# Reading the first heads' operands before the attention stage begins, and banded stores from ScalarE

**Trace summary.** The page is one execution under the profiler, slowest core; times in us unless marked ns, Lnnn a source line. Parts: engine busy times, 40 slices in busy tenths (PEclk is TensorE's granted clock), DMA queues, the critical chain, the costliest instruction groups (busy, mean ns, idle before and its releaser), DMA issues.

```text
span 2797.7 us, 46064 instructions
## 1 busy us (share of the span) xinstructions
PE 2035.0 (73%) x11644; PEld 1259.7 (45%) x11683; DVE 1820.1 (65%) x3801; ACT 1134.8 (41%) x2220; POOL 1032.4 (37%) x1010
## 2 busy tenths in 40 slices
PE   2659958579767799999996529926499999246772
PEld 1447734357634434444442329923144444135552
DVE  2945543745444589999995624438688988468782
ACT  1325523235424246666663114512155555114551
POOL 5200000300001446666663372444355555137134
PEclk9879979789988689999997569958699999658995
DMA  3565420655321712112113423313322222603332
GB/s 78 197 167 125 88 72 13 256 123 121 83 55 58 260 28 52 42 42 51 43 42 89 141 78 94 91 34 139 129 53 62 62 62 56 153 28 95 103 111 72
DMA packets 224511, 255.13 MB, mean 91 GB/s; under 512 B 30123, under 2 KB 153676, under 8 KB 223883
## 3 DMA queue, kind: packets, MB, share of 16 engines
q1 hardware_dynamic: 215148, 234.52, 29.9%
q0 software_dynamic: 9216, 18.89, 2.5%
HBM read 129.10 MB, written 123.37 MB: 90 GB/s over the span
## 4 chain that ended last, share of the span: by engine, by line
PE 39%; DVE 17%; issue 12%; DMA 11%; POOL 7%; SPq 6%; ACT 3%; DVEq 2%; POOLq 1%; ACTq 1%; PEldq 0%
DMA work<-work 5%; PE bank L1143 4%; PE bank L1224 4%; PE bank L1179 4%; PE bank L1217 4%; SPq L969 3%; PE bank L1199 3%; PE bank L2009 3%; DVE work L1389 3%; POOL rows_scr L1867 2%; DVE work L470 2%; PE bank L1607 2%; POOL work L662 2%; PE bank L1614 2%; DVE work L445 2%
## 5 line engine op out<-in xcount | busy, mean ns | idle before, releaser
L1286 ACT ACTIVATE work<-bank 128x1024 f32<-128x1024 f32 (+2 forms) x704 | 518.7, 741 | 500.2 <-PE bank L1179 233.3
L1389 DVE TENSOR_REDUCE work<-bank 128x1 f32<-128x512 f32 (+1 forms) x896 | 533.3, 628 | 75.2 <-PE bank L1143 56.5
L940 POOL TENSOR_TENSOR r_work<-work 128x1024 fp32r<-128x1024 f32 (+4 forms) x256 | 379.0, 1481 | 196.2 <-DVE r_work L940 105.7
L1143 PE MATMUL bank<-work 96*128 96x512 bf16 (+1 forms) x896 | 333.9, 377 | 52.0 <-DMA work<-v_scr 45.0
L940 DVE TENSOR_TENSOR r_work<-work 128x1024 fp32r<-128x1024 f32 (+3 forms) x256 | 296.4, 1158 | 20.6 <-ACT work L1286 19.3
L1179 PE MATMUL bank<-work 99*128 99x512 bf16 (+1 forms) x896 | 270.2, 363 | 21.7 <-DMA work<-work 21.1
L1217 PE MATMUL bank<-work 128*128 128x512 bf16 (+3 forms) x857 | 268.7, 373 | 4.1 <-ACT work L1300 0.6
L1386 DVE TENSOR_REDUCE work<-bank 96x4 f32<-96x512 f32 x192 | 131.7, 687 | 145.0 <-PE bank L1138 139.3
L1224 PE MATMUL bank<-r_work 128*128 128x512 f32 x512 | 212.6, 496 | 0.2 <-POOL r_work L940 0.2
L1876 POOL DMA_INDIRECT work<-made_scr,work x128 | 127.1, 993 | 224.8 <-DMA made_scr<-work 156.4
L662 POOL TENSOR_TENSOR work<-work 128x352 bf16<-128x352 f32 (+2 forms) x80 | 90.4, 1130 | 310.4 <-DVE work L789 310.4
(11 more groups left out here) (260 smaller groups left out, 4151.8 us busy)
## 6 DMA issues: line engine op xcount, KB each, us to landing
z_scr<-work SPq DMA_DIRECT2D x256, 64.0 KB
work<-k_stack SPq DMA_DIRECT2D x32, 444.0 KB
work<-q_stack SPq DMA_DIRECT2D x32, 432.0 KB
work<-rows_scr SPq DMA_DIRECT2D x108, 128.0 KB, 2.4
made_scr<-work SPq DMA_DIRECT2D x108, 128.0 KB
work<-q_stack SPq DMA_DIRECT2D x64, 192.0 KB
work<-k_stack SPq DMA_DIRECT2D x64, 192.0 KB
work<-z_scr SPq DMA_DIRECT2D x40, 256.0 KB, 6.3
```

The source lines that it names most:

```text
L940: eng.tensor_tensor(R["rest"][t % 4][:, lo:T], R["p"][t % 4][:, lo:T], R["high"][t % 4][:, lo:T], ALU.subtract).then_inc(S[name], 1)
L1143: last = pe.matmul(o[:, 0:w], R["q"][0:sr, j, t * P:(t + 1) * P], R["k"][0:sr, j, k0:k0 + w], start=True, stop=True)
L1286: act.activation(o, x, ACT.Exp, scale=SCALE).then_inc(S["exp"], 1)
L1389: ins = v.tensor_reduce(R["mh"][:, j % 4, t, k0 // CH:k0 // CH + 1], o[:, 0:w], AX_X, ALU.max)
```

**Starting point.**

| | us |
|---|---|
| median of 3 runs | 2804.89 |
| profiled execution, its own time | 2799.4 |
| span of its trace | 2797.7 |
| PE, DVE busy | 2035.0 (73%), 1820.1 (65%) |
| ACT, POOL busy | 1134.8 (41%), 1032.4 (37%) |
| z_scr<-work, SyncE's stores of sums, 64 KB each | x256 |
| work<-q_stack, work<-k_stack, banded loads of two heads | x32 each, 432 and 444 KB |
| work<-q_stack, work<-k_stack, loads of one head | x64 each, 192 and 192 KB |

**Reference program.**

```python
def _L0_tok_ref(...):                 # L = 2 layers, H = 8 heads of D = 16, T = 1024, batch 4
    x = tok_emb[tokens] + pos_emb[None, :, :]
    for l in range(L):
        h = layer_norm(x, ln1_g[l], ln1_b[l])
        # each query sees the keys within 16 positions of its own
        x = x + sliding_window_attn(h, attention_mask, Wq[l], Wk[l], Wv[l], Wo[l], bo[l])
        h = layer_norm(x, ln2_g[l], ln2_b[l])
        x = x + (jax.nn.relu(h @ W1[l] + b1[l]) @ W2[l] + b2[l])
    return x
...
    # _L0_attn_ref, full attention over the sequence
    scores = jnp.einsum('bhqc,bhkc->bhqk', q * scale, k)
    attn = jax.nn.softmax(scores, axis=-1)
    z = jnp.einsum('bhqk,bhkc->bhqc', attn, v).transpose(0, 2, 1, 3).reshape(b, l, c)
    z = z @ w_end + b_end
    return input_x + z
...
    # _L1_attn_ref, causal, q and k rotated, keys shared by pairs of heads
    att = jnp.einsum('bigph,bjgh->bgpij', q, k) / h ** 0.5
    att = jnp.where(causal, att, -jnp.inf)
    att = jax.nn.softmax(att, axis=-1)
    out = jnp.einsum('bgpij,bjgh->bgpih', att, v)
...
h = _L0_tok_ref(...)
h = h + _L0_attn_ref(_layernorm(h, axis=-1), ...)
h = h + _L0_ffn_ref(_layernorm(h, axis=-1), ...)      # 8 experts, top 2
h = h + _L1_attn_ref(_layernorm(h, axis=-1), ...)
h = h + _L1_ffn_ref(_layernorm(h, axis=-1), ...)      # 16 experts, top 2, and a shared one
return h
```

**Patch.** The projection stages take their buffers behind the place of the first slots (four in the banded and full modes, two in the causal one), and q, k and v of one slot now lie side by side. SyncE's part of the projection stage issues the loads of these first heads, and the constant rows of ones for them, itself. In the banded mode that is behind the last batch's stores and ahead of the wait for them; in the full mode heads 0 and 1 are read ahead of the last batch's stores and heads 2 and 3 behind them; in the causal mode heads 0 and 1 ahead of them. The attention stage loads only the other slots, all of them ahead of the first row. In the banded mode the stores of the sums are issued by ScalarE in place of SyncE, at the end of each head; and two fills of `vf` go from VectorE to GpSimd. Full and causal stores stay with SyncE.

```diff
@@ -108,13 +108,16 @@
         g["ahead"] = 1 if mode == "window" else 3
         g["evacs"] = {"window": 3, "full": 1, "causal": 2}[mode]
         g["slots"] = 2 * SLOTS if mode == "window" else SLOTS
+        g["early"] = {"window": 4, "full": 4, "causal": 2}[mode]
         g["late"], g["turn"] = mode == "full", {"window": 1, "full": 0, "causal": 6}[mode]
         g["fills"] = 2 if mode == "window" else 7 if g["packed"] else 1
         g["ones"] = 2 if mode == "window" else 1
+        g["ones_late"] = 0 if g["early"] == g["slots"] else g["ones"]
         before["calls"] += calls
         before["init"] += calls * g["fills"]
         before["ones"] += calls * g["ones"]
+        before["late"] += calls * g["ones_late"]
         before["stores"] += calls * (B // 2) * g["stores"]
         before["oev"] += calls * U * g["evacs"]
         before["z"] += calls * (U // 2) * len(g["z_parts"])
...
@@ -594,16 +597,20 @@
+        def slot_words(g):
+
+            return (g["nq"] + g["nk"]) // 2 + g["nt"] * HD
+
         def qkv_buffers(g):
-            take = area()
+            take = area(g["early"] * slot_words(g))
             r = dict()
-            r["h"] = take([2, 1184])
+            r["h"] = take([2, g["nk"]])
             r["f"] = take([3, CH])
             r["f2"] = take([3, CH]) if g["mode"] == "causal" else None
-            r["qp"] = [take([3, 1152], BF16) for _ in range(2)]
-            r["kp"] = [take([3, 1184], BF16) for _ in range(2)]
-            r["v"] = [take([H, 12, HD]) for _ in range(2)]
+            r["qp"] = [take([3, g["nq"]], BF16) for _ in range(2)]
+            r["kp"] = [take([3, g["nk"]], BF16) for _ in range(2)]
+            r["v"] = [take([H, g["nt"], HD]) for _ in range(2)]
             if g["mode"] == "causal":
                 r["cos"] = take([2, T])
                 r["sin"] = take([2, T])
@@ -801,7 +808,18 @@
                 sp.wait_ge(S["pads"], at(6 * (l + 1)))
                 settled(sp)
+            def early_heads(j0, j1):
+
+                if j0 == 0:
+                    wait_stored(sp, S, l, g, 1, 0)
+                    settled(sp)
+                    ones_in(sp, AT, g, 0, g["early"], AT["ones"])
+                for j in range(j0, j1, g["pair"]):
+                    load(sp, AT, g, 0, j)
+
             def body(i, p, more):
+                if p == 1 and not more and g["mode"] != "window":
+                    early_heads(0, 2)
                 b = 2 * i + p
                 n, stored = l * B + b, S[f"stored{p}"]
                 sp.wait_ge(S["q"], at(g["before"]["qk"] + n * n_qk(g) + len(g["q_chunks"])))
@@ -818,6 +836,7 @@
                              R["v"][p][:, :, 0:g["nt"], :].rearrange("p h t d -> p h (t d)")).then_inc(stored, 16)
             pairs(sp, body)
+            early_heads(0 if g["mode"] == "window" else 2, g["early"])
             for p in range(2):
                 wait_stored(sp, S, l, g, B // 2, p)
@@ -831,9 +850,11 @@
         def attn_buffers(g):
             take = area()
             r = dict()
-            r["q"] = take([g["slots"], g["nq"]], BF16)
-            r["k"] = take([g["slots"], g["nk"]], BF16)
-            r["vc"] = take([g["slots"], g["nt"], HD])
+            heads = take([g["slots"], slot_words(g)])
+            wq, wk = g["nq"] // 2, g["nk"] // 2
+            r["q"] = heads[:, :, 0:wq].bitcast(BF16)
+            r["k"] = heads[:, :, wq:wq + wk].bitcast(BF16)
+            r["vc"] = heads[:, :, wq + wk:].rearrange("p s (t d) -> p s t d", d=HD)
             if g["mode"] == "window":
                 r["vf"] = take([SLOTS, g["nt"], Z_ROWS])
                 r["p"] = [take([4 * g["qt"]]) for _ in range(3)]
...
@@ -940,27 +961,34 @@
             eng.tensor_tensor(R["rest"][t % 4][:, lo:T], R["p"][t % 4][:, lo:T], R["high"][t % 4][:, lo:T],
                               ALU.subtract).then_inc(S[name], 1)
+        def spread(rows, n):
+
+            return rows.unsqueeze(1).broadcast_to([rows.shape[0], n, rows.shape[1]])
+
+        def ones_in(sp, S, g, j0, j1, signal):
+
+            R = AB[g["mode"]]
+            for name, lo in (("q", STACK), ("k", g["score_rows"]))[0 if g["mode"] == "window" else 1:]:
+                sp.dma_start(R[name][lo:lo + 3, j0:j1, :], spread(k_ones[:, 0:R[name].shape[2]], j1 - j0)
+                             ).then_inc(signal, 16)
+
+        def load(sp, S, g, i, j):
+
+            R, n = AB[g["mode"]], g["pair"]
+            u, s = g["slots"] * i + j, load_sem(S, g, j)
+            for name, stack, width in (("q", q_stack, g["nq"]), ("k", k_stack, g["nk"])):
+                sp.dma_start(R[name][0:STACK, j:j + n, :],
+                             stack[bass.ds(u * HD, n * HD), :, 0:width].rearrange(
+                                 "(n d) s t -> (d s) n t", n=n)).then_inc(s, 16)
+            if g["mode"] == "window":
+                sp.dma_start(R["k"][STACK:STACK + 3, j:j + n, :],
+                             spread(k_mask[bass.ds(i, 1), :, 0:g["nk"]].rearrange("b r t -> (b r) t"), n)
+                             ).then_inc(s, 16)
+            sp.dma_start(R["vc"][:, j:j + n, :, :].rearrange("p n t d -> p n (t d)"),
+                         v_flat[bass.ds(u, n), :, 0:g["nt"] * HD].rearrange("u p x -> p u x")).then_inc(s, 16)
+
         def attn_sp(sp, S, l, g):
             R = AB[g["mode"]]
-
-            def load(i, j):
-
-                n = g["pair"]
-                u, s = g["slots"] * i + j, load_sem(S, g, j)
-                for name, stack, width in (("q", q_stack, g["nq"]), ("k", k_stack, g["nk"])):
-                    sp.dma_start(R[name][0:STACK, j:j + n, :],
-                                 stack[bass.ds(u * HD, n * HD), :, 0:width].rearrange(
-                                     "(n d) s t -> (d s) n t", n=n)).then_inc(s, 16)
-                if g["mode"] == "window":
-                    sp.dma_start(R["k"][STACK:STACK + 3, j:j + n, :],
-                                 spread(k_mask[bass.ds(i, 1), :, 0:g["nk"]].rearrange("b r t -> (b r) t"), n)
-                                 ).then_inc(s, 16)
-                sp.dma_start(R["vc"][:, j:j + n, :, :].rearrange("p n t d -> p n (t d)"),
-                             v_flat[bass.ds(u, n), :, 0:g["nt"] * HD].rearrange("u p x -> p u x")).then_inc(s, 16)
-
-            def spread(rows, n):
-
-                return rows.unsqueeze(1).broadcast_to([rows.shape[0], n, rows.shape[1]])
             def row(i, j):
                 s = slot_sem(S, "row", j)
@@ -970,6 +998,8 @@
                                  R["ap"][0:g["nt"], j % 4, x, 0:g["qt"]]).then_inc(s, 16)
             def store(i, j):
+                if g["mode"] == "window":
+                    return
                 u, s = g["slots"] * i + j, slot_sem(S, "z", j)
                 sp.wait_ge(S["oev"], at(g["before"]["oev"] + (l * U + u + 1) * g["evacs"]))
                 if g["packed"]:
@@ -990,25 +1020,20 @@
                     row(i + (j + 1) // g["slots"], (j + 1) % g["slots"])
                 store(i, j)
-            for name, lo in (("q", STACK), ("k", g["score_rows"]))[0 if g["mode"] == "window" else 1:]:
-                sp.dma_start(R[name][lo:lo + 3, :, :], spread(k_ones[:, 0:R[name].shape[2]], g["slots"])
-                             ).then_inc(S["ones"], 16)
-            load(0, 0)
-            if g["pair"] == 1:
-                load(0, 1)
-            load(0, 2)
+            if g["early"] < g["slots"]:
+                ones_in(sp, S, g, g["early"], g["slots"], S["late"])
+            for j in range(g["early"], g["slots"], g["pair"]):
+                load(sp, S, g, 0, j)
             row(0, 0)
             if not g["late"]:
                 row(0, 1)
-            for j in range(4 if g["pair"] == 2 else 3, g["slots"], g["pair"]):
-                load(0, j)
             n = g["slots"]
             with sp.Fori(0, U // n - 1) as i:
                 for j in range(n):
                     body(i, j, True, True)
                     if (j + 1) % g["pair"] == 0:
                         sp.wait_ge(S["pv"], at(step_no(g, l, i, j + 1, 0)))
-                        load(i + 1, j + 1 - g["pair"])
+                        load(sp, S, g, i + 1, j + 1 - g["pair"])
             for j in range(n):
                 body(U // n - 1, j, j < n - 2, j < n - 1)
             for x in range(2):
@@ -1099,6 +1124,9 @@
                     constant(wide[:, :, :, 2 * Z_ROWS:], 0.0)
             for j in range(2):
                 if g["mode"] == "window":
+                    if j == 0:
+                        pool.memset(R["vf"][:, :, :, HD:3 * HD], 0.0).then_inc(S["init_k"], 1)
+                        pool.memset(R["vf"][:, :, :, 3 * HD:], 1.0).then_inc(S["init_k"], 1)
                     values(0, j, True)
                 else:
                     value_rest(0, j)
@@ -1254,6 +1282,8 @@
                     turn_max(0, j)
             for t in range(g["ahead"]):
                 score_step(0, 0, t)
+            if g["ones_late"]:
```

(29 more changed lines are left out.)

**Estimate beforehand.** Cold loads at the attention stage starts and TensorE's waits for row transfers in the banded loop were taken as the cost. Savings of 8 + 3 + 4 + 14 = 29 us from 2804.89 gave 2776 us, range 2758 to 2795 us.

**After the run.** New time over old: 0.9888, so faster.

The changed kernel takes 2775.15 us (median of 4 runs, 2770.72 to 2777.63) beside 2803.88 us for the kernel before (4 runs, 2802.19 to 2806.61): 28.7 us less, a ratio of 0.9888 with a 95% interval of 0.9871 to 0.9906. The profiled execution took 2770.72 us, its trace spans 2769.0 us.

A forecast was written before the change was run, and what follows sets the result against it.

The forecast's parts named there:

- four terms of the sum: Savings at full start 8 us, causal start 3, banded starts 4, inside banded loop 14; together 29 us of 2804.89.
- Full stage: Start of full attention: heads 0 and 1 load ahead of the last batch's stores, saving 8 of the 9.12 us wait.
- Causal stage: Start of causal attention: the load of the first heads leaves the chain of waits, saving 3 of 3.31 us.
- Banded starts: Loads queue behind the last store, saving 3 of 7.94 us; first row transfer delayed; 2 us net per layer, 4 in all.
- Banded loop: Stores on ScalarE let loads issue about 1.1 us sooner, so rows land earlier; half of 28.3 us waits saved, 14 us.
- half of 28.3 us of row waits: Banded loop, both layers: TensorE's row waits of 28.3 us taken to halve, since transfers still share the DMA engines; 14 us.
- the 1 us of issue: Banded loop: ScalarE gains about 1 us of issue per head, said to fit as it is busy 2.9 of 5.3 us.
- The way to slower: First rows wait at banded starts and ScalarE delays exponentials; with 11 us gained elsewhere, 2832 us; chance of slower 0.05.
- 6 us a layer for the first rows: Slower case, each banded start: first rows wait behind four pair loads, +6 us a layer.
- 0.4 us of delay by ScalarE in each of 64 heads: Slower case, banded loop: ScalarE's store issue delays an exponential on TensorE's path by 0.4 us per head, +26 us.

**Why the prediction was right.**

The predicted time was 2776 us and the measured one 2775.15 us. The main cause of the outcome is the one that the prediction named: SyncE issues loads sooner, so the transfers that TensorE waits for land sooner. In the full and the causal stage these are the loads of the first head, and 9.4 us and 4.2 us left their starts. In the two banded stages they are also the three rows of maxima that each head has sent into its q operand by DMA, which queue behind the loads of later heads, and 12.0 us left there.

That the two times meet so closely is in part luck. The four terms of the sum (8, 3, 4 and 14 us) measured 9.4, 4.2, 3.0 and 9.0 us, 25.6 us in place of 29. The 5.1 us by which the causal loop was shorter, which the prediction did not name and the change can't be credited with, filled the gap, less 2.0 us lost elsewhere.

- **Full stage, predicted 8 us, measured 9.4 us.** The prediction took the 9.12 us load for a cold read of the first head and did not ask why the same load took 3.31 us in the causal stage. It missed what stood ahead of it: SyncE had issued a load of 2,048 KB of expert weights into the same queue 0.8 us before the first head's. With the weights alone issued behind the first heads, nothing read early, the wait fell to 3.31 us and the kernel took 2798.25 us, ratio 0.9968 (0.9954 to 0.9983) to the kernel before. Two thirds of this term (6.3 us) needed no early reading at all.
- **Causal stage, predicted 3 us, measured 4.2 us.** Right in kind: with the two heads read at the start of the stage again, the first matmul came 4.5 us later. The issue of the loads (about 1 us) left the chain too, which the load's 3.31 us does not hold. The trace also has the causal loop 5.1 us shorter, but its length does not follow the code. The kernel with only the banded stores moved, and the one with only the weights moved, have it short as well (371.9 and 372.2 us) with the causal code of before, and the changed kernel with another order at the banded starts has it long (374.5 us).
- **Banded starts, predicted 4 us for both layers, measured 3.0 us** up to the third head. As the prediction said, the first row now queues behind four pair loads (a wait of 5.09 us in layer 0, 0.41 us before), and the third head's row no longer does (none, 3.29 us before). With the rows issued first, the two waits were 0.40 and 3.90 us and the time was 2775.9 us: the order moves most of the wait and doesn't remove it.
- **Banded loop, predicted 14 us, measured 9.0 us** (5.8 and 3.2 us). This is the term that was mis-sized. The mechanism is shown: with the stores left on SyncE and only the load issued ahead of them, TensorE's row waits fell from 28.3 to 18.5 us and the kernel took 2791.99 us, ratio 0.9959 (0.9947 to 0.9972). So the store cost time by holding up the issue of the load. But the prediction took half of 28.3 us of row waits, of which 7.4 us stood ahead of the first and third heads, where the early loads act. The other 20.9 us fell to 12.1 us, 8.8 us less, and TensorE was busy for 2.1 us less in the loops. Exponentials of ScalarE that come late give 2.7 us back at five value matmuls, which the prediction had put at nothing: it held the 1 us of issue against ScalarE's mean idle time, but one issue took 2.12 us, and in the last two heads of a layer 0.8 to 0.9 us of issue was already too long.
- **Parts that don't add up.** The prediction added its terms. With only the stores moved the kernel took 2796.03 us (7.7 us less), with only the heads read early 2791.89 us (11.9 us less), together 28.7 us less, 9 us more than the sum, with some 8 us of uncertainty. TensorE's idle time says it more firmly: in the loops it is 22.5 us with the stores alone, 25.7 us with the heads alone, 13.8 us with both, 27.7 us with neither, so 6.7 us more went than the two parts take away alone. Two more kernels that differ from these only outside the banded stages gave 15.1 us with both (the causal heads read at the start of their stage again) and 27.5 us with neither (the weights moved). Why the row waits shrink so much more when both are done is open; that both act on one program order of SyncE, in which row, store and load hold each other up, is an argument and not shown.
- **The way to slower did not come.** It named 6 us a layer for the first rows, and they did wait 4.7 and 5.1 us more, but the third head gave 3.3 and 3.4 us of it back and the first load came about 3 us sooner. It also named 0.4 us of delay by ScalarE in each of 64 heads, and there were five delays of 0.46 to 0.61 us.

**What to carry to other kernels.**

When a stage begins with a long load, look at what was issued into the same queue just before it: a weight load that is needed much later may be most of the wait, and moving it is a one-line change. On an engine that issues loads, rows and stores in one program order, issue a large load ahead of a store when a small transfer that the compute waits for is queued behind that load; alone, that did at least as much here as moving the store to another engine. The price is that the store lands later and its buffer comes free later (ScalarE once waited 3.49 us for it). Time parts of a change together as well as alone, since waits in one program order need not add up.

**What the runs showed of the hardware.**

The causal loop came in two lengths, 371.0 to 372.2 us and 374.5 to 376.1 us, over eight profiled executions of eight kernels, and the split doesn't follow the code of that stage. Over the 32 of the stage, the 128x512 subtraction on VectorE takes 927 to 949 ns on the mean in the short form and 1200 to 1201 ns in the long one; all shapes and operands are the same. GpSimd's own operations shift against it: its 128x384 subtraction takes 1142 to 1159 ns in the short form and 932 to 933 ns in the long one. That the two engines get in each other's way, and that the forms differ in which of them is slowed, fits these numbers, but no run isolates it.

TensorE's granted clock in the banded loops lay between 0.95 and 0.98 over the executions, and with it the busy time of the same 1,707 or 1,708 matmuls between 165.46 and 171.91 us. A difference of a few us in the length of such a loop says little from one profile; idle time, or the timed runs, say more.
